# The second cross attention: four plane buffers, quarters of the output projection, a maximum in two parts, values evacuated by ScalarE

**Profiler page.** The page is one execution under the profiler, slowest core; times in us unless marked ns, Lnnn a source line. Parts: engine busy times, 40 slices in busy tenths (PEclk is TensorE's granted clock), DMA queues, the critical chain, the costliest instruction groups (busy, mean ns, idle before and its releaser), DMA issues. The chain is left out here.

```text
span 2121.6 us, 32242 instructions
## 1 busy us (share of the span) xinstructions
PE 1753.3 (83%) x9613; PEld 1229.7 (58%) x9613; DVE 1557.0 (73%) x2744; ACT 1153.5 (54%) x1804; POOL 821.0 (39%) x687
## 2 busy tenths in 40 slices
PE   4877886999844589989988988998898898884997
PEld 3554555888712446656655665665565566453886
DVE  4884775787755478778777877877777787775887
ACT  2432222776621566666666665666666576563453
POOL 4650111233333463444346345434533634411233
PEclk9987998899956799999999999999999999997998
DMA  5102774000000499899989989998998998882000
GB/s 203 50 0 94 292 287 189 2 1 0 1 0 30 99 197 193 182 189 188 188 185 192 195 176 189 188 193 187 191 192 170 199 192 183 180 167 87 1 9 10
DMA packets 722858, 290.11 MB, mean 137 GB/s; under 512 B 700892, under 2 KB 705020, under 8 KB 722044
## 3 DMA queue, kind: packets, MB, share of 16 engines
q1 hardware_dynamic: 722796, 289.36, 59.9%
HBM read 112.24 MB, written 0.92 MB: 53 GB/s over the span
## 5 line engine op out<-in xcount | busy, mean ns | idle before, releaser
L2147 DVE TENSOR_REDUCE xa_negmax<-xa_psum 128x1 f32<-128x1500 f32 x224 | 385.4, 1720 | 219.2 <-PE xa_psum L2055 219.2
L2265 ACT ACTIVATE xa_h<-xa_psum,xa_rinv 128x1000 f16<-128x1000 f32 x448 | 372.1, 881 | 236.1 <-DVE xa_rinv L2154 144.1
L2162 DVE SCALAR_TENSOR_TENSOR xa_h<-xa_psum,xa_rinv,xa_h 128x500 f16<-128x500 f32 x672 | 452.8, 729 | 55.3 <-ACT xa_h L2265 55.3
L2253 ACT ACTIVATE xa_psum<-xa_psum,xa_negmax 128x1500 f32<-128x1500 f32 x224 | 332.6, 1485 | 195.0 <-DVE xa_negmax L2147 195.0
L2053 PE MATMUL xa_psum<-xa_c_hi,xa_q_hi 128*128 128x500 f32 x672 | 293.2, 436 | 143.9 <-DVE xa_h L2162 134.7
L2073 PE MATMUL xa_psum<-xa_prT,xa_n_hi 128*128 128x512 f16 (+1 forms) x768 | 278.1, 362 | 5.5 <-DMA xa_prT<-xa_h 3.2
L2074 PE MATMUL xa_psum<-xa_prT,xa_n_hi 128*128 128x512 f16 (+1 forms) x768 | 274.4, 357 | 0.0
L2075 PE MATMUL xa_psum<-xa_prT,xa_n_lo 128*128 128x512 f16 (+1 forms) x768 | 273.0, 356 | 0.0
L2055 PE MATMUL xa_psum<-xa_c_hi,xa_q_lo 128*128 128x500 f32 x672 | 271.3, 404 | 0.0
L2054 PE MATMUL xa_psum<-xa_c_lo,xa_q_hi 128*128 128x500 f32 x672 | 270.5, 403 | 0.0
L2053 PEld LDWEIGHTS xa_psum<-xa_c_hi,xa_q_hi 128*128 128x128 f32 x672 | 131.5, 196 | 231.5 <-DVE xa_h L2162 183.9
(11 more groups left out here) (296 smaller groups left out, 3373.5 us busy)
## 6 DMA issues: line engine op xcount, KB each, us to landing
ctxN<-in_ctxP SPq DMA_DIRECT2D x16, 1536.0 KB, 9.3
xa_ctxP<-in_ctxP SPq DMA_DIRECT2D x32, 768.0 KB, 4.8
ctxT<-in_ctxT SPq DMA_DIRECT2D x16, 1500.0 KB, 6.3
xa_ctxT<-in_ctxT SPq DMA_DIRECT2D x32, 750.0 KB, 4.7
xa_prT<-xa_h SPq DMA_TRANSPOSE x224, 5.5
up<-in_F_up SPq DMA_DIRECT2D x1, 2048.0 KB, 9.2
down<-in_F_down SPq DMA_DIRECT2D x1, 2048.0 KB, 13.3
gate<-in_F_gate SPq DMA_DIRECT2D x1, 1024.0 KB, 4.9
```

The costliest lines, as they stand in the source:

```text
L2147: nc.vector.tensor_reduce(negmax[:, s % 2, :], psum[:, bank:bank + 3, 0:W], AX.XY, ALU.max, negate=True)\
L2162: nc.vector.scalar_tensor_tensor(h[:, H_SLOT[s], 1, a:z], psum[:, bank + j, 0:W], rinv[:, s % 2, :], h[:, H_SLOT[s], 0, a:z], ALU.mult, AL ...
L2253: nc.scalar.activation(psum[:, bank:bank + 3, 0:W], psum[:, bank:bank + 3, 0:W], ACT.Exp, bias=negmax[:, s % 2, :], accum_out=rs[:, s % 2, ...
L2265: nc.scalar.activation(h[:, H_SLOT[s], 0, a * W:z * W].rearrange("p (a c) -> p a c", c=W), psum[:, bank + a:bank + z, 0:W], ACT.Identity, ...
```

**Starting point.**

| what | value |
|---|---|
| median of 3 runs | 2121.29 us (2121.03 to 2125.9) |
| profiled execution: time, span | 2123.42 us, 2121.6 us |
| PE, DVE, ACT, POOL busy, share of the span | 83%, 73%, 54%, 39% |
| the block: first maximum, last maximum | start at 709.3 us, at 1899.9 us |
| one pair: exponentials with the same wait before them | start at 1395.15 us and 1470.69 us |
| in 1384 to 1459 us (75 us): PE, DVE, ACT, POOL busy | 67.41, 58.19, 48.72, 34.03 us |
| the same: granted clock, DMA share | 0.95, 0.90 |
| output projection, in one pair | 32 matmuls of 275 ns, 1419.4 to 1427.2 us |

**Task.**

```
q = (x @ w_q).reshape(B, SQ, 16, 64);  k, v = split(context @ w_kv)
scores = einsum('bqhd,bkhd->bhqk', q * 64 ** -0.5, k)
out = einsum('bhqk,bkhd->bqhd', softmax(scores), v).reshape(B, SQ, 1024)
x = layernorm(x + (out @ w_out + b_out) * tanh(gate))
```

**Patch.** The probabilities get four slots instead of three, in an order that puts the reuse at the turn of a pair four units apart. The output projection is done in quarters in steps 7 to 10 instead of halves in 7 and 8, and residual, norm, store and logits move to steps 11, 12 and 13. The maximum is two reductions: one over the first two banks, when their scores are ready, which leaves its result in a spare column of the second bank, and one over the 512 columns from there to the end of the third bank (the 11 other spare columns hold -3e38). The values are evacuated by ScalarE, ahead of the exponentials of the unit, instead of by VectorE after the low part. Of the residual, the part that does not need the projection (x plus the gated bias) is computed by GpSimd, and VectorE does one instruction instead of two.

```diff
@@ -1834,11 +1834,12 @@
     EVACUATE = {max(GROUP_UNITS[g]) + UPS: g for g in range(NG)}
-    H_SLOT = [s % 3 for s in range(NU)]
+    H_SLOT = [0, 1, 2, 0, 1, 2, 0, 1, 2, 3, 0, 1, 2, 3]
     P_SLOT = [GA * (s // UPS) + s % UPS if s % UPS < GA else 2 * GA + s % UPS - GA for s in range(NU)]
...
     NB = H1 // HB
-    PROJECT, OUTPUT, RESIDUAL, NORMALISE, STORE, LOGITS = {3: 0, 4: 1, 5: 2, 6: 3}, {7: 0, 8: 1}, 9, 10, 11, 12
+    PROJECT, OUTPUT, RESIDUAL, NORMALISE, STORE = {3: 0, 4: 1, 5: 2, 6: 3}, {7: 0, 8: 1, 9: 2, 10: 3}, 11, 12, 13
+    LOWEST = -3.0e38
     SCALE = DH1 ** -0.5
@@ -1851,13 +1852,13 @@
         n_hi, n_lo = sb("n_hi", [128, 2, CP], fp16), sb("n_lo", [128, 2, CP], fp16)
-        h = sb("h", [128, 3, 2, CP], fp16)
+        h = sb("h", [128, 4, 2, CP], fp16)
         prT = sb("prT", [128, 2 * GA + UPS - GA, 2 * KT, 128], fp16)
...
         on = sb("on", [128, H1, 2, SP])
-        ybo = sb("ybo", [128, D])
+        gated_bias, xg = sb("gated_bias", [128, D]), sb("xg", [128, 1, D])
         psum = ctx.enter_context(nc.psum_tensor("xa_psum", [128, 8, 512], fp32))
@@ -1870,7 +1871,9 @@
         pv_ready, on_kept = sem("pv_ready"), sem("on_kept")
-        on_zeroed, y_ready, ybo_ready = sem("on_zeroed"), sem("y_ready"), sem("ybo_ready")
+        on_zeroed, y_ready, bias_ready, xg_ready = sem("on_zeroed"), sem("y_ready"), sem("bias_ready"), sem("xg_ready")
+        two_ready = sem("two_ready")
+        flat_psum = psum[:, :, :].rearrange("p a b -> p (a b)")
         block = ctx.enter_context(nc.Block())
@@ -1963,13 +1966,22 @@
             t.open_pool(pool)
+            open_sems(pool, 1, xg_ready)
             pool.memset(on[:, :, :, :], 0.0).then_inc(on_zeroed, 1)
+            pool.tensor_scalar(gated_bias[:, :], k.bout_row1x[:, :], k.gate_tanh[:, :], None, ALU.mult).then_inc(bias_ready, 1)
+
+            def gated(i):
+
+                pool.wait_ge(bias_ready, 1)
+                pool.wait_ge(t.r_ready, last(i))
+                pool.tensor_tensor(xg[:, :, :], k.x_tok[:, bass.ds(i, 1), :], gated_bias[:, :].unsqueeze(1), ALU.add)\
+                    .then_inc(xg_ready, 1)
...
-                pool.wait_ge(scores_ready, last(i, (b + 1) * UPS, NU))
+                pool.wait_ge(scores_ready, last(i, 2 * (b + 1) * UPS, 2 * NU))
                 pool.sem_inc(splitting, 1)
@@ -2009,10 +2021,10 @@
                     split_c(i + 1, 0)
-                if not first:
-                    t.pool_rstd(pool, i - 1, 0)
                 split_n(i, 1)
                 if not first:
+                    gated(i - 1)
+                    t.pool_rstd(pool, i - 1, 0)
                     t.pool_store(pool, i - 1, 0)
@@ -2021,13 +2033,14 @@
             windows(PAIRS - 1, end=True)
+            gated(PAIRS - 1)
             t.pool_rstd(pool, PAIRS - 1, 0)
...
             open_sems(pe, NB, q_ready)
-            open_sems(pe, NU, scores_ready)
+            open_sems(pe, 2 * NU, scores_ready)
             open_sems(pe, NG, pv_ready)
@@ -2053,7 +2066,8 @@
                     done = nc.tensor.matmul(out, ql, c_hi[:, b, a:z], start=False, stop=True)
-                done.then_inc(scores_ready, 1)
+                    if j:
+                        done.then_inc(scores_ready, 1)
@@ -2076,19 +2090,23 @@
-            def outputs(i, half):
-
-                if half == 0:
+            def outputs(i, part):
+
+                if part == 0:
                     pe.wait_ge(on_kept, this(i, NG, NG))
-                for x in range(half * H1 // 2, (half + 1) * H1 // 2):
+                for x in range(part * H1 // 4, (part + 1) * H1 // 4):
                     done = nc.tensor.matmul(psum[:, 7, 0:128], on[:, x, :, :], k.value_out[:, x, :],
                                             start=(x == 0), stop=(x == H1 - 1))
-                if half:
+                if part == 3:
                     done.then_inc(y_ready, 1)
...
                 scores(i, s)
+                if s == STORE and not first:
+
+                    pe.wait_ge(t.r_ready, this(i - 1))
+                    t.tensor_transpose(pe, i - 1, 0, psum[:, 7, 128:256])
                 if s >= UPS or not first:
@@ -2104,10 +2122,6 @@
                 if s == STORE and not first:
-
-                    pe.wait_ge(ybo_ready, this(i - 1))
-                    t.tensor_transpose(pe, i - 1, 0, psum[:, 7, 128:256])
-                if s == LOGITS and not first:
                     pe.wait_ge(t.feat_stored, this(i - 1))
@@ -2124,9 +2138,9 @@
                     values(*group_at(i + 1, s))
-                for half in range(2):
-                    outputs(i, half)
-                pe.wait_ge(ybo_ready, this(i))
+                for part in range(4):
+                    outputs(i, part)
+                pe.wait_ge(t.r_ready, this(i))
                 t.tensor_transpose(pe, i, 0, psum[:, 7, 128:256])
@@ -2135,16 +2149,19 @@
         def _(dve):
-            open_sems(dve, NU, max_ready, total_ready, rinv_ready)
+            open_sems(dve, NU, two_ready, max_ready, total_ready, rinv_ready)
             open_sems(dve, 3 * NU, h2_ready)
-            open_sems(dve, NG, on_kept)
-            open_sems(dve, 1, ybo_ready)
             t.open_vector(dve)
...
                 bank = 3 * (s % 2)
-                dve.wait_ge(scores_ready, this(i, s + 1, NU))
-                nc.vector.tensor_reduce(negmax[:, s % 2, :], psum[:, bank:bank + 3, 0:W], AX.XY, ALU.max, negate=True)\
+                top = (bank + 1) * 512 + W
+                dve.wait_ge(scores_ready, this(i, 2 * s + 1, 2 * NU))
+                nc.vector.tensor_reduce(psum[:, bank + 1, W:W + 1], psum[:, bank:bank + 2, 0:W], AX.XY, ALU.max)\
+                    .then_inc(two_ready, 1)
+                dve.wait_ge(two_ready, this(i, s + 1, NU))
+                dve.wait_ge(scores_ready, this(i, 2 * s + 2, 2 * NU))
+                nc.vector.tensor_reduce(negmax[:, s % 2, :], flat_psum[:, top:top + 512], AX.X, ALU.max, negate=True)\
                     .then_inc(max_ready, 1)
@@ -2162,24 +2179,12 @@
-            def evacuate(i, g):
-                units, b = GROUP_UNITS[g], g // 2
-                m, p0 = len(units), (units[0] % UPS) * UQ
-                dve.wait_ge(pv_ready, this(i, g + 1, NG))
-                if g == 0:
-
-                    dve.wait_ge(y_ready, last(i))
-                nc.vector.tensor_scalar(on[:, :, b, p0:p0 + m * UQ],
-                                        psum[:, 6, 0:128 * m].rearrange("p (s h) -> p h s", h=H1),
-                                        unscale[:, :], None, ALU.mult).then_inc(on_kept, 1)
-
             def residual(i):
...
                 dve.wait_ge(y_ready, this(i))
-                nc.vector.tensor_tensor(ybo[:, :], psum[:, 7, 0:128], k.bout_row1x[:, :], ALU.add).then_inc(ybo_ready, 1)
-                dve.wait_ge(ybo_ready, this(i))
-                nc.vector.scalar_tensor_tensor(t.r[:, :, :], ybo[:, :].unsqueeze(1), k.gate_tanh[:, :],
-                                               k.x_tok[:, bass.ds(i, 1), :], ALU.mult, ALU.add).then_inc(t.r_ready, 1)
+                dve.wait_ge(xg_ready, this(i))
+                nc.vector.scalar_tensor_tensor(t.r[:, 0, :], psum[:, 7, 0:128], k.gate_tanh[:, :], xg[:, 0, :],
+                                               ALU.mult, ALU.add).then_inc(t.r_ready, 1)
                 t.vector_moments(dve, i, 0)
@@ -2188,19 +2193,17 @@
                     low_part(*unit(i, s - 1))
-                if s >= UPS or not first:
-                    at = evacuation_at(i, s)
-                    if at:
-                        evacuate(*at)
                 if not first:
...
                         t.vector_normalise(dve, i - 1, 0)
-                    if s == LOGITS:
+                    if s == STORE:
                         t.vector_logits(dve, i - 1, 0, psum[:, 7, 0:E])
...
             def prologue():
+                for bank in (1, 4):
+                    dve.memset(psum[:, bank, W:512], LOWEST)
                 dve.memset(h[:, :, :, C:CP].rearrange("p a b c -> p (a b) c"), 0.0)
@@ -2209,7 +2212,6 @@
                 nc.vector.tensor_scalar(unscale[:, :], n_unit[:, :], 1.0 / P_ONE, None, ALU.mult).then_inc(scale_ready, 1)
-                dve.wait_ge(on_zeroed, 1)
                 dve.wait_ge(scale_ready, 2)
@@ -2217,10 +2219,6 @@
                 low_part(i, NU - 1)
-                for s in range(UPS):
-                    at = evacuation_at(i + 1, s)
-                    if at:
-                        evacuate(*at)
                 residual(i)
@@ -2232,7 +2230,21 @@
             open_sems(act, 2 * NU, h1_ready)
+            open_sems(act, NG, on_kept)
             t.open_scalar(act)
+            act.wait_ge(on_zeroed, 1)
+            act.wait_ge(scale_ready, 3)
+
+            def evacuate(i, g):
+                units, b = GROUP_UNITS[g], g // 2
+                m, p0 = len(units), (units[0] % UPS) * UQ
+                act.wait_ge(pv_ready, this(i, g + 1, NG))
+                if g == 0:
+
+                    act.wait_ge(y_ready, last(i))
```

(21 more changed lines are left out.)

**Effect.** Faster: a run takes 3.8% less time than it did.

The changed kernel takes 2044.03 us (median, 2042.05 to 2048.15), the kernel before 2123.6 us in the same rounds: a ratio of 0.9622, with a 95% interval of 0.9602 to 0.9642. About 80 us went. Where in the span they went is read from the first and the last exponential of the block.

A forecast was written before the change was run, and what follows sets the result against it. Most units of the second cross attention were taken to end at TensorE, the rest at a 4.77 us loop. Per pair 75.5 - 9.7 + 6.2 = 72.0 us gave 2065 us, shaded to 2058 us for partly hidden waits; range 1995 to 2100 us.

The forecast's parts named there:

- The turn of the pair: Units 0 and 1 of a second cross attention pair: no wait for a transpose, 15.1 to 9.0 us, -6.1 us a pair.
- The maximum in two parts: VectorE's loop in units without a projection: about 4.35 us instead of 4.77 in four more units, -1.6 us a pair.
- The quarters: Output projection's quarters fill loop slack in units 7 to 10, which fall from 21.9 to 19.9 us, -2.0 us a pair.
- The evacuation by ScalarE: TensorE waits for the values' bank, 1.7 us at three groups and 1.1 us at the fourth, +6.2 us a pair.
- The clock: Slower case: four new TensorE pauses each halve its clock, 2 us each, 80 us a pair, 2190 us; chance of slower 0.07.

**Why the prediction was right in direction and 14 us off.**

The forecast was 2058 us from a sum of 72.0 us a pair (2065 us), shaded down; measured were 2044 us and, in the pair that was read, 70.6 us. The main cause of the outcome is the fourth slot for the probability planes: put alone into the kernel before, it brought the kernel to 2044.1 us, the whole of the measured gain. The faster maximum and the quarters gain as well, but together no more than the late evacuation by ScalarE costs. The residual's first part on GpSimd was not tested by itself.

A pair has fourteen units, numbered 0 to 13. "Unit 4-5" below is the time from the start of the exponentials of unit 4 to the start of those of unit 5. Point by point:

- The turn of the pair (units 0 and 1). Forecast: the high part of the probabilities (ScalarE's float16 plane) no longer waits 5.67 us for a transpose, TensorE's clock no longer falls, and the two units go from 15.1 to 9.0 us. Measured: 10.25 us, of which 1.45 us is the new wait for the evacuation, so 8.8 us without it. With the slots alone the two units took 9.54 us. Right, in mechanism and size; putting the old three slots back into the changed kernel cost 72.6 us, 4.5 us a pair.
- The maximum in two parts. Forecast: reductions of 1.9 us in all, and a loop of 4.35 us instead of 4.77 in four units beside the turn, 1.6 us a pair. Measured: 1.21 and 0.69 us, and 4.40 us in two of the four units only (2-3 and 12-13). Unit 13-0 takes 4.52 us. Unit 11-12 takes 5.05 us even with the evacuation moved forward on ScalarE, where TensorE no longer waits for it, because the change also puts the residual and its moments there, and VectorE computes them ahead of the reciprocal for which the high part waits (1.56 us and not 0.65). The four units gave 0.7 us. This step missed: the forecast left out what it costs to move the residual into such a unit. With one reduction in place of two the changed kernel took 48.6 us more. What was not in the term is that an earlier maximum also makes TensorE's waits for the evacuation shorter (72 us in all, 91 us with one reduction), and that the first pair, which has little else to wait for, gains 7.2 us.
- The quarters. Forecast: 2.0 us a pair in the units 7 to 10, all by the quarters. Measured: 2.3 us without the wait for the evacuation, but only 0.8 us of it is from the quarters: with halves in their place these units took 21.7 us and not 21.0. The other 1.5 us is in units 9 and 10, which took 5.19 and 5.14 us before and 4.39 and 4.40 us in that run; they no longer hold the residual and the norm, and their maximum is faster. (By the 4.77 us of an ordinary unit before, the first is about 0.8 us of the 1.5, an estimate.) The size came out by luck, as one part of it was put down to another. In the whole kernel halves cost 22.3 us, 1.4 us a pair, as they also lengthen a wait for the evacuation by 0.5 us.
- The evacuation by ScalarE. Forecast: TensorE waits 1.7 us at three groups and 1.1 us at the fourth, 6.2 us a pair, all of it lost. The wait came as forecast; its size is the term that missed most. The trace shows four waits of 1.71, 1.07, 1.27 and 1.10 us, 5.2 us in all. What they cost is 4.3 us a pair, as measured by moving the evacuation one place forward on ScalarE: 1.5, 1.2, 1.4 and 0.2 us. The last wait is almost free, because its unit is held at 5.05 us by VectorE's residual anyway. That the waits themselves are shorter has its cause in one row: the forecast took 4.4 us from the start of an exponential to the end of its high part from a unit whose high part waited 0.33 us for VectorE. Its neighbour before the change, also with a query projection, took 3.91 us (1409.67 to 1413.58), and the four stretches after the change 3.92 to 3.98 us:

```profile
1409.67 1.49 ACT L2253 ACTIVATE xa_psum<-xa_psum,xa_negmax 128x1500 f32<-128x1500 f32 x1 [0.96 <-DVE xa_negmax L2147]
...
1411.92 1.66 ACT L2265 ACTIVATE xa_h<-xa_psum,xa_rinv 128x1000 f16<-128x1000 f32 x2
```

- The clock. The way to a slower kernel was that each of the four pauses drops TensorE to half its clock. It did not come: the granted clock was 1.00 behind all four pauses, the longest of 1.71 us. It was 0.69 behind one of 3.56 us (with the old slots in the changed kernel) and 0.50 behind one of 4.27 us (before).

The whole adds up by units: turn without its wait -6.3 (15.10 to 8.80), other units of the loop (13-0, 2-3, 11-12, 12-13) -0.7, units 7 to 10 without their wait -2.3, the waits +4.3, in all -4.9 us a pair; the forecast had -6.1, -1.6, -2.0 and +6.2. So two misses stood against each other: the waits were forecast 1.9 us too dear and the gain of the loop 0.9 us too high. The forecast also took one pair times sixteen. Over the block the later pairs went from 75.17 to 70.57 us in the mean, 4.6 us each and not 4.9, since the turn that was read was a long one, and the first pair, which has no turn, lost 6.1 us by the faster maximum.

Moving the evacuation back to VectorE gave 59.8 us, moving it one place forward on ScalarE 59.0 us. So the late evacuation was a matter of its place and not of its engine. The evacuation began at 1401.72 us as the high part ended, though its values had been done at 1398.46 us. The Trainium skill, "PSUM — Partial Sum Buffer", section "Engine vs sequencer instructions", says that the queues of ScalarE, VectorE and GpSimd are strict FIFO, so that an instruction does not pass the one in front of it. The trace agrees.

The instruction's own length was not the trouble: 0.69 us on ScalarE, against 0.74 us on VectorE before. The Trainium skill, "ScalarE: Activation LUTs", section "What ACT_TABLE_LOAD costs", gives about 280 ns + 0.833 ns an element for an activation with one operand by pointer, an estimate of 0.71 us for 512 elements, and the trace agrees.

**What to carry to other kernels.**

Where a ring of buffers does not divide the length of the loop, count the distance of reuse at the turn: three slots over fourteen units left only two units there, and one more slot with its own order gave the whole gain of this change. The order is part of it. Four slots taken in turn (unit modulo 4) would put unit 12 and the next pair's unit 0 into one slot, again two units apart; that follows from counting and was not run. When work moves to an engine that is less busy, what counts is where it stands in that engine's program relative to the moment another engine needs it, not the share of busy time: the same 0.7 us instruction behind a 1.66 us one cost 59 us more than ahead of it. Work that is off the critical path in one unit can be on it in another: the residual's 0.8 us on VectorE made the unit into which it was moved 0.65 us longer. When a large change lands near its forecast, undo its parts one by one all the same: here a part that was meant to help took back about as much as two others gave.

**What the runs showed of the hardware.**

Four pauses of TensorE of 1.07 to 1.71 us in 70.6 us left the granted clock at 1.00. The stall at the turn was followed by a lower clock each time, but not always by the same. In the kernel before, fifteen turns have pauses of 4.0 to 4.6 us. In the 5 us behind them the granted clock is 0.50 to 0.54 at eight turns, where the next unit takes 6.27 to 6.29 us, and 0.66 at seven, where it takes 5.22 to 5.79 us. The length of the pause does not tell them apart: behind pauses of 4.12 and 4.09 us the windows are (us, busy PE, PEld, DVE, ACT, POOL, granted clock, DMA share, GB/s)

```profile
939.54:944.54 5.00, 5.00 (x15) 2.81 (x16) 3.37 (x6) 2.96 (x5) 4.24 (x2) 0.66 0.76 144
1014.05:1019.05 5.00, 5.00 (x12) 3.31 (x13) 2.40 (x5) 2.89 (x4) 4.23 (x2) 0.50 0.75 142
```

With the old slots in the changed kernel, pauses of 3.4 to 4.3 us were followed by 0.66 at fourteen turns and by 0.50 at one, behind a pause of 3.67 us. What decides between the two is not shown. 0.50 is the lower level, 1.2 GHz, for the whole stretch; 0.66 is a mean over both levels.

The DMA queue's packets took 91.3% of the sixteen engines' time before and 97.0% after in the stretch from 1100 to 1700 us (the view of the DMA, queue, packets, MB and share; before, then after, then with the evacuation back on VectorE), with the median transpose landing in 5.5 and 5.6 us before and after:

```profile
q1 hardware_dynamic: 351397, 112.75, 91.3%
```

```profile
q1 hardware_dynamic: 373748, 119.90, 97.0%
```

```profile
q1 hardware_dynamic: 397630, 127.43, 103.4%
```

A share of 97% was not a limit: with the evacuation moved to VectorE the block was another 59.7 us shorter with the same transfers. The share goes above 100% there, so it is a rough measure. In that run high parts wait for transposes again: 1.4 us between 1380 and 1455 us, but 7.1 us in the second pair (767 to 836 us), which takes 68.6 us where the later ones take 66.5.
